# A six-layer decoder on Trainium2: paired window products, row maxima folded into the score matmul, and a transposed last quantization

### What does this kernel compute?

```python
# 0: attention over a window of 7 neighbours, 16 heads
scores = einsum('bhld,bhlwd->bhlw', Q, Kw) / 4
fw = softmax(scores) * conn
fw = fw / (fw.sum(-1) + 1e-9)
x = x + (einsum('bhlw,bhlwd->bhld', fw, Vw).reshape(b, l, d) @ wo.T + bo)
# 1 ("b"), masked, and 4 ("x"), cross attention: full 128x128 softmax, 16 heads
attn = softmax(q @ k.T / 4); x = x + (attn @ v) @ Wo.T + bo
# 5: ternary weights, activations quantized to 8 bits by their row's largest size
def act_quant(x):
    scale = 127.0 / clip(max(abs(x), axis=-1), 1e-05)
    return clip(round(x * scale), -128, 127) / scale
def weight_quant(w):
    scale = 1.0 / clip(mean(abs(w)), 1e-05)
    return clip(round(w * scale), -1, 1) / scale
h = act_quant(x) @ weight_quant(w1).T            # 256 -> 1024
h = silu(depthwise_conv1d(h, conv_w, conv_b))
x = x + act_quant(h) @ weight_quant(w2).T        # 1024 -> 256
```

### What was edited?

- Set-up: the sums of absolute weights of the last sublayer are taken by ScalarE, not VectorE.
- Window attention: the products of q with k and of the weights with v are taken for two neighbours in one VectorE instruction. The last two additions on VectorE are gone; the three partial sums that remain each go through the output projection, which accumulates them in PSUM (12 float32 matmuls of 256 columns instead of 4).
- Masked and cross attention: the three parts of the maxima become three more rows of `Sq` (against three rows of ones in `Sk`), written by a DMA from `mT` for each sequence; the matmul L1441 is gone. The split on POOL, the transpose and the copy are done for each sequence by itself.
- Last sublayer: the absolute values, the running maxima and the multiplication by a broadcast scale are gone. The hidden values of one sequence are transposed in float32 into two banks (8 transposes), VectorE takes the largest size of each row there, ScalarE scales and rounds from there, VectorE takes the rounding constant away into bf16, 8 bf16 transposes bring it back and ScalarE copies it for the second product.
- All orders of `ORDER` are new: the interleaving of the four chains differs on every engine.

The diff, cut to its core (the tables of events, the strings of `ORDER`, the buffers and the causal attention's new index are left out):

```diff
-    e.wait_ge(ld["f_" + name], 16)
-    e.tensor_reduce(a[:], w[:], AX.X, ALU.add, apply_absolute_value=True).then_inc(*done(name + "_abs"))
-    yield
...
+    for name in ("w1t", "w2t"):
+        e.wait_ge(ld["f_" + name], 16)
+        e.activation(k[name][:], k["f_" + name][:], ACT.Abs, accum_out=k["a_" + name][:]).then_inc(*s.act.now(name + "_abs"))
+        yield
...
-    for w in (0, 1, 2, 4, 5, 6):
-        if w == 0:
-            e.wait_ge(*act("a_k"))
-        if w == RING:
+    e.wait_ge(*act("a_k"))
+    for w in (0, RING):
+        if w:
             e.wait_ge(*pe("a_sc0"))
-        e.tensor_tensor(halves(ring[:, w % RING]), q, halves(t["kp"])[:, :, w:w + T], ALU.mult).then_inc(*done(f"a_qk{w}"))
+        e.tensor_tensor(pair_of_slots(ring, 0, 1), spread(q, 1, 2), pair_of_windows(t["kp"], w), ALU.mult).then_inc(*done(f"a_qk{w + 1}"))
+        yield
+        e.tensor_tensor(halves(ring[:, 2]), q, halves(t["kp"])[:, :, w + 2:w + 2 + T], ALU.mult).then_inc(*done(f"a_qk{w + 2}"))
...
-    def weighted(w, slot):
+    def weighted(w, first, step):
         e.wait_ge(*pe(f"a_e{w}"))
-        e.tensor_tensor(halves(ring[:, slot]), bank(c, w % 2), halves(t["vp"])[:, :, w:w + T], ALU.mult).then_inc(*done(f"a_pv{w}"))
+        e.tensor_tensor(pair_of_slots(ring, first, step), c.ps.rearrange("p i (a t) -> p i a t", t=T), pair_of_windows(t["vp"], w - 1),
+                        ALU.mult).then_inc(*done(f"a_pv{w}"))
 
     e.wait_ge(*act("a_v"))
-    for w in range(4):
-        weighted(w, w)
-        yield
-    for w, slot, free in ((4, 1, "a_ac1"), (5, 3, "a_ac3"), (6, 1, "a_ac4")):
-        e.wait_ge(*pool(free))
-        weighted(w, slot)
-        yield
-    e.wait_ge(*dve("a_pv6"))
-    e.tensor_tensor(flat(ring[:, 0]), flat(ring[:, 0]), flat(ring[:, 1]), ALU.add).then_inc(*done("a_ac6"))
-    yield
-    e.wait_ge(*pool("a_ac5"))
-    e.wait_ge(*dve("a_ac6"))
-    e.tensor_tensor(flat(ring[:, 3]), flat(ring[:, 0]), flat(ring[:, 2]), ALU.add).then_inc(*done("a_oT"))
+    weighted(1, 0, 1)
+    yield
+    weighted(3, 2, 1)
+    yield
+    e.wait_ge(*pool("a_ac1"))
+    e.wait_ge(*pool("a_ac3"))
+    weighted(5, 1, 2)
+    yield
+    e.wait_ge(*pe("a_e6"))
+    e.wait_ge(*pool("a_ac4"))
+    e.tensor_tensor(halves(ring[:, 1]), bank(c, 0), halves(t["vp"])[:, :, 6:6 + T], ALU.mult).then_inc(*done("a_pv6"))
...
-    cv = t["cv"]
-    yield from peak_vector(e, c, HT // 2 - 1)
-    e.wait_ge(*dve("g_ax3"))
-    e.tensor_tensor(flat(t["amx"]), flat(t["peak"][:, 0]), flat(t["peak"][:, 1]), ALU.max).then_inc(*done("g_ax"))
-    yield
-    e.wait_ge(*pe("g_aT"))
-    e.tensor_reduce(qs[:, 4, :], ps[:, 0, 0:N].rearrange("p (b f) -> p b f", b=B), AX.X, ALU.max).then_inc(*done("g_ah"))
-    e.wait_ge(*dve("g_ah"))
-    e.tensor_scalar(qs[:, 4, :], qs[:, 4, :], 2e-5, None, ALU.max).then_inc(*done("g_clh"))
-    e.wait_ge(*dve("g_clh"))
-    e.reciprocal(qs[:, 5, :], qs[:, 4, :]).then_inc(*done("g_rch"))
-    e.tensor_scalar(qs[:, 7, :], qs[:, 4, :], k["w2t_back"][:, 0:1], None, ALU.mult).then_inc(*done("g_bkh"))
-    e.wait_ge(*dve("g_rch"))
-    e.tensor_scalar(qs[:, 6, :], qs[:, 5, :], 127.0, None, ALU.mult).then_inc(*done("g_sch"))
-    yield
-    e.wait_ge(*pe("g_sb"))
-    for b in range(B):
-        e.tensor_tensor(cv[:, :, b, :], cv[:, :, b, :], spread(ps[:, 1, T * b:T * b + T], 1, HT), ALU.mult).then_inc(*done(f"g_mu{b}"))
-        yield
-    for b in range(B):
+    for b in range(B):
+        e.wait_ge(*pe(f"g_t{b}"))
+        e.tensor_reduce(qs[:, 4, b:b + 1], flat(ps), AX.X, ALU.max, apply_absolute_value=True).then_inc(*done(f"g_ah{b}"))
+        e.wait_ge(*dve(f"g_ah{b}"))
+        e.tensor_scalar(qs[:, 5, b:b + 1], qs[:, 4, b:b + 1], 2e-5, 1.0 / 127, ALU.max, ALU.mult).then_inc(*done(f"g_zh{b}"))
+        e.wait_ge(*dve(f"g_zh{b}"))
+        e.reciprocal(qs[:, 6, b:b + 1], qs[:, 5, b:b + 1]).then_inc(*done(f"g_sch{b}"))
+        e.tensor_scalar(qs[:, 7, b:b + 1], qs[:, 5, b:b + 1], k["w2t_back"][:, 0:1], None, ALU.mult).then_inc(*done(f"g_bkh{b}"))
+        yield
         e.wait_ge(*act(f"g_ro{b}"))
-        e.tensor_scalar(t["hq"][:, :, b, :], cv[:, :, b, :], -ROUND, None, ALU.add).then_inc(*done(f"g_r2{b}"))
+        e.tensor_scalar(t["hqT"][:, b], t[f"ro{b}"], -ROUND, None, ALU.add).then_inc(*done(f"g_r2{b}"))
...
-    if i > 1:
-        yield from peak_vector(e, c, i - 1)
...
-    e.wait_ge(*pe(f"{tag}_mT"))
-    e.copy(t["mT"], ps[0:3 * H * B, 0, :].bitcast(BF16)[:, 0:T]).then_inc(*done(f"{tag}_mT"))
-    yield
+    for b in range(B):
+        e.wait_ge(*pe(f"{tag}_mT{b}"))
+        e.copy(t["mT"][:, b], ps[0:3 * H, 0, :].bitcast(BF16)[:, 0:T]).then_inc(*done(f"{tag}_mT{b}"))
+        yield
...
-        if i > 1:
-            size(i - 1)
-            yield
...
-    size(HT // 2 - 1)
-    yield
-    for b in range(B):
-        v = t["cv"][:, :, b, :]
-        e.wait_ge(*dve(f"g_mu{b}"))
-        e.activation(v, v, ACT.Identity, bias=k["rounder"][:, 0:1]).then_inc(*done(f"g_ro{b}"))
+    for b in range(B):
+        e.wait_ge(*dve(f"g_sch{b}"))
+        e.activation(t[f"ro{b}"], flat(ps), ACT.Identity, scale=t["qs"][:, 6, b:b + 1], bias=k["rounder"][:, 0:1]).then_inc(*done(f"g_ro{b}"))
+        yield
+    for b in range(B):
+        e.wait_ge(*pe(f"g_q{b}"))
+        e.copy(t["hq"][:, :, b, :], ps[:, b, :].bitcast(BF16).rearrange("p (m t) -> p m t", t=T)).then_inc(*done(f"g_hq{b}"))
...
+def maxima_tensor(e, c, tag, k, b):
+
+    e.wait_ge(*c.pool.at(f"{tag}_m3_{b}"))
+    e.transpose(c.ps[:, 0, :].bitcast(BF16)[0:3 * H, 0:T], c.t["m3"][:, b].rearrange("p i h -> p (i h)"), k["ident_bf"][:]).then_inc(*c.pe.now(f"{tag}_mT{b}"))
...
+        if v == 2 * B - 1:
+            e.wait_ge(*act(f"{tag}_mT0"))
         for i, mm in scores(e, c, v, ROWS + masked):
             mm.then_inc(*done(f"{tag}_s{2 * v + i}"))
         yield
-    half = ps[:, 0, :].bitcast(BF16)
-    e.wait_ge(*pool(f"{tag}_m3"))
-    e.transpose(half[0:3 * H * B, 0:T], flat(t["m3"][:]), k["ident_bf"][:]).then_inc(*done(f"{tag}_mT"))
-    yield
-    rows = ROWS + masked
+        if v == 2 * B - 2:
+            e.wait_ge(*dve(f"{tag}_mx{2 * v}"))
+            maxima_tensor(e, c, tag, k, 0)
+            yield
+    maxima_tensor(e, c, tag, k, 1)
+    yield
+    rows = MAX_ROW[tag] + 3
     for u in range(2 * B):
         b, o = u // 2, u % 2
         if u == 0:
-            e.wait_ge(*act(f"{tag}_mT"))
+            e.wait_ge(*act(f"{tag}_mT1"))
         else:
             e.wait_ge(*act(f"{tag}_ex{u - 1}" if o else f"{tag}_ou{b - 1}"))
+        if o == 0:
+            e.wait_ge(c.spread[f"max{b}"], 16 if masked else 32)
         for i in range(2):
             for j in range(KT):
                 for x in range(2):
                     h, c0 = 4 * i + 2 * x + o, T * (2 * j + x)
-                    n = KT * B * h + B * j + b
-                    own = k["of_max_bf"][0:3 * H * B, n:n + 1].broadcast_to([3 * H * B, T])
-                    e.matmul(ps[:, i, c0:c0 + T], own, t["mT"], start=True, stop=False)
-                    mm = e.matmul(ps[:, i, c0:c0 + T], t["Sk"][0:rows, h, j, b, :], t["Sq"][0:rows, h, j, b, :], start=False, stop=True)
+                    mm = e.matmul(ps[:, i, c0:c0 + T], t["Sk"][0:rows, h, j, b, :], t["Sq"][0:rows, h, j, b, :], start=True, stop=True)
...
-        if w >= 2:
-            e.wait_ge(*dve(f"a_pv{w - 2}"))
+        if w >= 2 and w % 2 == 0:
+            e.wait_ge(*dve(f"a_pv{w - 1}"))
         for j in range(KT):
             i = KT * w + j
             mm = e.matmul(ps[:, w % 2, N * j:N * j + N], k["expand_bf"][:, i % 4, :], flat(t["fwT"][:, i // 4]), start=True, stop=True)
         mm.then_inc(*done(f"a_e{w}"))
-        yield
+        if w % 2 or w == WIN - 1:
+            yield
     k["need"](e, k["ld"]("wo0T"))
     k["need"](e, k["pos_at"]("pick"))
     k["need"](e, k["weight_at"]("bias3"))
-    e.wait_ge(*dve("a_oT"))
-    project_tensor(e, c, t["ring"][:, 3], k["wo0T"], k, 0).then_inc(*done("a_pr"))
+    e.wait_ge(*dve("a_pv5"))
+    e.matmul(ps[:, 1, :], k["pick"][:, 0, :], spread(k["bias3"][:], 1, B), start=True, stop=False)
+    for slot in (0, 2, 1):
+        e.wait_ge(*dve("a_pv6") if slot == 1 else pool("a_ac5" if slot else "a_ac4"))
+        for b in range(B):
+            for j in range(KT):
+                mm = e.matmul(ps[:, 1, D * b:D * b + D], t["ring"][:, slot, j, b, :], k["wo0T"][:, j, :], start=False,
+                              stop=slot == 1 and b == B - 1 and j == KT - 1)
+    mm.then_inc(*done("a_pr"))
...
-    e.wait_ge(*dve("g_ax"))
-    for b in range(B):
-        mm = e.transpose(ps[:, 0, T * b:T * b + T], t["amx"][:, b, :], k["ident"][:])
-    mm.then_inc(*done("g_aT"))
-    yield
-    e.wait_ge(*dve("g_sch"))
-    for b in range(B):
-        mm = e.matmul(ps[:, 1, T * b:T * b + T], spread(t["qs"][:, 6, b], 1, 128), k["ident"][:], start=True, stop=True)
-    mm.then_inc(*done("g_sb"))
-    yield
+    e.wait_ge(*dve(f"g_si{HT // 2 - 1}"))
+    for b in range(B):
+        if b:
```

(149 more changed lines are left out.)

26 lines of the change are left out of this document (11 added, 15 removed).

### Where does the old version spend its time?

The page is one execution under the profiler, slowest core; times in us unless marked ns, Lnnn a source line. Parts: engine busy times, 40 slices in busy tenths (PEclk is TensorE's granted clock), DMA queues, the critical chain, the costliest instruction groups (busy, mean ns, idle before and its releaser), DMA issues.

```text
span 460.5 us, 9011 instructions; the slowest of 8 cores (447.9 to 460.5 us)
## 1 busy us (share of the span) xinstructions
PE 366.9 (80%) x3518; PEld 291.7 (63%) x3518; DVE 351.6 (76%) x784; ACT 254.0 (55%) x425; POOL 161.8 (35%) x257
## 2 busy tenths in 40 slices
PE   0798887687749887899899799999979999943336
PEld 0696556354437776678677588898868888732214
DVE  1657879979999754775889974949348698999987
ACT  2445223325125775578566445573745988988643
POOL 3914300765987642100413311221321331234230
PEclk9999879768977998999999989999989888875556
DMA  7992002232242240001324213131441300000001
GB/s 186 283 290 71 1 1 68 53 133 69 71 128 78 74 121 20 1 1 35 95 77 131 79 36 104 29 111 36 113 130 34 105 1 2 24 0 1 1 0 68
DMA packets 32922, 32.97 MB, mean 72 GB/s; under 512 B 5312, under 2 KB 30880, under 8 KB 32880
## 3 DMA queue, kind: packets, MB, share of 16 engines
q1 hardware_dynamic: 32208, 31.34, 24.2%
q10 hardware_dynamic: 672, 1.07, 1.0%
HBM read 12.40 MB, written 1.05 MB: 29 GB/s over the span
## 4 chain that ended last, share of the span: by engine, by line
PE 49%; DVE 32%; issue 6%; ACT 6%; POOL 3%; DMA 2%; SPq 0%; DVEq 0%; POOLq 0%; ACTq 0%
PE banks L1366 7%; PE banks L1403 4%; PE banks L1521 4%; PE banks L1395 4%; PE banks L1479 3%; DVE chain_m L777 3%; PE banks L1441 3%; PE banks L1442 3%; DVE chain_arena L914 2%; PE banks L459 2%; DVE chain_arena L870 2%; PE banks L1383 2%; PE banks L1496 2%; DMA lmul<-in_l_mult 2%; DVE chain_arena L1075 2%
## 5 line engine op out<-in xcount | busy, mean ns | idle before, releaser
L777 DVE TENSOR_REDUCE chain_m<-banks 128x4 f32<-128x512 f32 x64 | 41.4, 684 | 17.3 <-PE banks L1395 17.3
L1751 POOL TENSOR_TENSOR chain_arena<-chain_arena 128x512 bf16<-128x512 f32 x24 | 28.7, 1203 | 47.8 <-ACT chain_arena L1170 47.7
L1395 PE MATMUL banks<-chain_arena 96*128 96x128 bf16 (+1 forms) x384 | 31.8, 231 | 8.1 <-issue 6.1
L1185 ACT ACTIVATE chain_arena<-banks 128x1024 f32<-128x1024 f32 x32 | 32.4, 1021 | 10.2 <-PE banks L1442 10.1
L1137 ACT ACTIVATE chain_xn<-chain_xa,chain_nm,chain_rs 128x256 f32<-128x256 f32 x48 | 27.6, 632 | 17.7 <-POOL chain_nm L1736 17.6
L1441 PE MATMUL banks<-chain_xn,of_max_bf 96*128 96x128 bf16 x256 | 35.6, 232 | 1.5 <-ACT chain_arena L1185 0.8
L1442 PE MATMUL banks<-chain_arena 97*128 97x128 bf16 (+1 forms) x256 | 35.4, 231 | 0.0
L1395 PEld LDWEIGHTS banks<-chain_arena 96*128 96x128 bf16 (+1 forms) x384 | 25.4, 103 | 14.0 <-issue 8.0
L1833 POOL TENSOR_TENSOR chain_arena<-chain_arena 128x256 f32<-128x256 f32 x16 | 18.4, 1152 | 43.3 <-DVE chain_arena L1075 43.2
L1731 POOL TENSOR_SCALAR chain_ng<-chain_sv 128x2 f32<-128x2 f32 x24 | 5.6, 233 | 78.0 <-DVE chain_sv L768 77.9
L1441 PEld LDWEIGHTS banks<-chain_xn,of_max_bf 96*128 96x128 bf16 x256 | 26.7, 105 | 3.8 <-ACT chain_arena L1185 1.9
(11 more groups left out here) (311 smaller groups left out, 1052.7 us busy)
## 6 DMA issues: line engine op xcount, KB each, us to landing
chain_arena<-chain_arena SPq DMA_DIRECT2D x144, 128.0 KB, 2.4
chain_xn<-in_ctx SPq DMA_DIRECT2D x4, 256.0 KB, 6.3
chain_xa<-in_x SPq DMA_DIRECT2D x4, 256.0 KB, 6.8
late<-in_w1t SPq DMA_DIRECT2D x1, 1024.0 KB, 12.7
f_w2t<-in_w2t SPq DMA_DIRECT2D x1, 1024.0 KB, 14.9
out<-chain_xa SPq DMA_DIRECT2D x4, 256.0 KB, 2.2
wqkv0T<-in_wqkv0T ACTq DMA_DIRECT2D x1, 768.0 KB, 7.9
wihT<-in_whh SPq DMA_DIRECT2D x1, 768.0 KB, 6.7
```

The lines of the kernel that those rows point to most:

```text
L777: e.tensor_reduce(m, s.rearrange("p (j o) t -> p j o t", o=2), AX.X, ALU.max, negate=True).then_inc(*c.dve.now(f"{tag}_mx{u}"))
L1185: e.activation(flat(t["p"][:, u % 2]), flat(ps), ACT.Exp, scale=SCALE).then_inc(*done(f"{tag}_ex{u}"))
L1395: mm = e.matmul(c.ps[:, i, c0:c0 + T], t["Sq"][0:rows, h, j, b, :], t["Sk"][0:rows, h, j, b, :], start=True, stop=True)
L1751: e.tensor_tensor(flat(t["P" + name][:, 2]), flat(t["r" + name]), flat(t["P" + name][:, 1]), ALU.subtract).then_inc(*c.pool.now(f"{tag}_{n ...
```

### How long did it take before?

| | |
|---|---|
| time before, median of 2 runs | 461.53 us (460.7 to 462.35) |
| the profiled execution's own time | 462.66 us |
| its span on the slowest core (core 5) | 460.5 us |
| spans of the 8 cores | 447.9 to 460.5 us |
| busy TensorE (PE) | 366.9 us, 80% of the span |
| busy VectorE (DVE) | 351.6 us, 76% |
| busy ScalarE (ACT) | 254.0 us, 55% |
| busy GpSimd (POOL) | 161.8 us, 35% |
| chain that ended last, by engine | PE 49%, DVE 32%, issue 6%, ACT 6%, POOL 3%, DMA 2% |
| mean granted TensorE clock of core 5 | 0.872 |

### Faster or slower?

The kernel now needs 9.7% more time.

The changed kernel takes 506.5 us (median of 11, 503.5 to 516.3), against 461.6 us for the kernel before (median of 10, run beside it). The ratio is 1.097, with a 95% interval of 1.092 to 1.103: 45 us slower, where 14.5 us faster had been forecast. Executions differ in which cores are granted a lower TensorE clock, so the median of a kernel can lie some us above its shortest time.

What follows compares the result with a forecast made beforehand. No single limit: TensorE in one stretch, VectorE in others. Terms 12 + 6 - 2 = 16 us gained gave 445.5 us from 461.5; with 1.5 us kept back for waits, 447 us, 8 chances in 10 for 435 to 461.

Steps and rivals of the forecast that it cites:

- The strongest way to the other side: Masked and cross attention: maxima DMAs queue on SyncE, stalling TensorE 2 us, 16 times; near 477 us; over 2% slower: 0.09.
- the additions, fixed costs, weight sums and running maxima: VectorE work leaving: 15 us for window attention and weight sums, 8.1 us for the running maxima at the end.
- The extra projections: Window attention: 32 more projection matmuls, 8.4 us of TensorE, set against the VectorE savings; 6 us gain kept.
- the 17 us of maxima matmuls that left: In the middle, 256 maxima matmuls go, about 17 us of TensorE, nearly all in full stretches; 12 us gain kept.
- the full stretch that was named: Between 276 and 322 us, TensorE was said to be busy 45.92 of 46 us.
- the 2 us that the last sublayer was to lose: Last sublayer: VectorE loses 8.1 us of running maxima, TensorE gets 64 float32 and 64 bf16 transposes; 2 us lost.

### Why was the prediction wrong?

**The main cause.** The changed kernel is 45 us slower because the causal attention's maxima matmul, which adds the row maxima to the transposed scores, shrank from 96 to 48 rows while it still alternates with float32 transposes over all 128 rows. The steps between the two kinds stop TensorE for about 0.12 us each on average: a pair of transpose and matmul takes 0.42 us at the full clock where it took 0.17, and (0.42 - 0.17) / 2 = 0.12. By the starts it is 0.15 us on the way to the 48-row matmul (0.26 against 0.11) and 0.10 on the way back (0.16 against 0.06). With this matmul back at 96 rows, and all else of the change kept, the kernel took 453.3 us. With 48 rows kept and each pass of 8 pairs grouped, 8 transposes and then 8 matmuls, it took 458.6 us (450.8 at the shortest). The kernel before became as slow, 507.3 us, when the same matmul was cut to 64 of its 96 rows, and stayed at 460.7 us with 65. The Trainium skill, "TensorEngine Tiling (Array Packing)", section "Tiling Modes", names a 64-row configuration of the array beside the full one, and says that "Changing tiling mode (not just tile) drains the TensorE". The trace agrees with that rule: the step lies between 64 and 65 rows, and it is the changes that cost, not the small matmuls. That the array goes to that configuration for these matmuls is argued from this, as the profile does not show it.

**How large it is.** Averaged over the pairs that the next one follows at once (113 in the changed kernel, 114 before), a pair took 0.516 us in the changed kernel and 0.176 us before. For 128 pairs that is 128 x 0.34 = 43.5 us. At the full clock it would be about 128 x 0.24 = 31 us; the rest comes with the clock, which fell from 1.00 to 0.50 soon after the first of these passes began. From 240 to 360 us it averaged 0.68, against 0.96 in the kernel before and 0.98 with 96 rows. Between the changed kernel and the one with 96 rows lie 506.5 - 453.3 = 53.2 us. The 10 us that the pairs leave over are, by estimate, other work of the same stretch at the lower clock: eight score matmuls there took 0.62 us at the full clock and 1.03 us at the lower one.

**The step that failed.** The prediction went through the window attention, the masked and cross attention, and the last sublayer, and gave the causal attention no term: its instructions were as many as before and one operand was smaller, which looked free or better. That was the step that failed: this untouched-looking stage cost 43.5 us, by the pairs above. The shape of an operand was the change. It stands in one line that the diff printed above leaves out (`[0:3 * H]` for `[0:3 * H * B]`, beside an `is_transpose` matmul of full height).

**The strongest way to the other side** had been named as DMAs of the maxima that stall every second pass, ending near 477 us. It was the wrong mechanism. With 96 rows and these DMAs in place the kernel was 7 us faster than before. In that run the second passes, whose score matmuls take in the maxima that these DMAs bring, waited 1.9 us in all, for ScalarE. No wait of theirs for a DMA shows, where 16 stalls of 2 us had been priced; the one wait of TensorE for a spreading DMA, 3.1 us, was before score matmuls of a first pass.

**What was right, and what was mis-sized.** Without the pairs' cost, in the run with 96 rows, the change does gain: 0.985 of the time before, 7 us, where 14.5 were forecast. VectorE's work fell by 26.5 us (351.6 to 325.1 us busy on the slowest cores), about the 23 us that the additions, fixed costs, weight sums and running maxima had been put at. TensorE's work was sized too low. The extra projections were taken as 32 more matmuls of the profile, 8.4 us; they are 64 more (32 before, 96 after), as a float32 matmul of this kind appears twice in the count, and their busy time went from 10.3 us to 27.9 us in the run with 96 rows. There TensorE was busy for 379.7 us against 366.9 before, so the 17 us of maxima matmuls that left were more than paid back. The 256 maxima matmuls of the masked and cross attention had been put "nearly all in full stretches", and the full stretch that was named, 276 to 322 us, held none of them: about half stood from 138 to 230 us and half from 322 to 414 us, where TensorE was busy for 39 to 43 of 46 us. What filled the named stretch was, in part, the causal attention. That the missing half of the gain went to these two terms is argued from the sums; no run had the projections or the leaving matmuls alone, nor the 2 us that the last sublayer was to lose.

**What stays open.** In the run with 96 rows the slowest core had a clock of 0.73 from 92 to 138 us and 0.77 from 138 to 184 us. Another core of the same execution had 0.87 and 0.99, and a span of 439.4 us against 451.3. Which work in that stretch loses the clock was not tried.

### What carries over to other kernels?

Look at the row counts of matmuls that stand next to each other, not only at their number: a matmul over 48 or 64 rows between float32 transposes of full height cost a stop on the way in and on the way out here. Either pad it with zero rows to more than 64 (96 rows cost nothing here, 453.3 us in place of 506.5) or group the low ones apart from the full ones, which won back nearly as much (458.6 us). And when a diff changes an index or an operand's shape in a stage that it seems to leave alone, cost that stage too; first count how often the instruction stands in the trace, as a float32 matmul may stand there twice.

### What did the runs show of the hardware that was not expected?

- Alternating between 128 rows and 48 or 64 took about 0.12 us for each change at the full clock, on average; 65 rows in place of 64 removed it (pairs of 0.17 and 0.42 us).
- The stop isn't shown as idle time: TensorE reads 50.00 of 50 us busy with 274 matmuls. It is seen in the starts, and in weight loads that idle under "issue" (14.2 us for 128 loads).
- With TensorE shown as busy without a gap, the granted clock still stood at 0.50 from 250 to 253 us. A busy share of 100% in the profile doesn't say that the full clock is granted.
